# Scales from sums of squares on ScalarE, block products in layer 2 from batch 1, and two of W1's block sums on GpSimd

**Profile.** How to read it: one execution, slowest core, us unless ns; L and a number is a source line. 1 busy time by engine, 2 the same in 40 slices (tenths; PEclk the granted TensorE clock), 3 DMA queues, 4 the chain that set the end, 5 groups by cost and what they waited for, 6 DMA issues and landing times.

```text
span 1206.8 us, 26214 instructions
## 1 busy us (share of the span) xinstructions
PE 1200.5 (99%) x10280; PEld 1007.5 (83%) x10280; DVE 1063.2 (88%) x1401; ACT 767.4 (64%) x1027; POOL 4.5 (0%) x12
## 2 busy tenths in 40 slices
PE   9999999999999999999999999999999999999998
PEld 4456667778888888888888888888888888888887
DVE  7898888788989988899988989889899888999886
ACT  4666556576766667566765756767666675667653
POOL 0000000000000000000000000000000000000000
PEclk9999999999999999999999999999999999999999
DMA  7325522112131121211212022120301212012201
GB/s 312 107 70 222 219 83 71 36 36 71 36 106 36 35 70 50 90 35 35 71 68 70 35 72 67 35 70 35 104 35 35 70 44 95 35 35 70 71 36 36
DMA packets 38669, 87.66 MB, mean 73 GB/s; under 512 B 5856, under 2 KB 6112, under 8 KB 35680
## 3 DMA queue, kind: packets, MB, share of 16 engines
q1 hardware_dynamic: 37328, 78.41, 18.9%
q0 software_dynamic: 1152, 8.39, 1.9%
q10 hardware_dynamic: 144, 0.26, 0.1%
HBM read 70.27 MB, written 16.78 MB: 72 GB/s over the span
## 4 chain that ended last, share of the span: by engine, by line
PE 87%; DVE 3%; issue 1%; ACT 1%; DVEq 0%; ACTq 0%
PE banks L1677 14%; PE banks L1679 14%; PE banks L1678 14%; PE q_ps L1677 8%; PE q_ps L1679 8%; PE q_ps L1678 8%; PE out_ps L1679 7%; PE out_ps L1677 7%; PE out_ps L1678 7%; DVE h_ring L956 1%; ACT u L765 0%; DVE u L1269 0%; DVE w_sums L956 0%; DVE x_max L942 0%; DVE u L1157 0%
## 5 line engine op out<-in xcount | busy, mean ns | idle before, releaser
L1677 PE MATMUL banks<-x_hi,w_hi 128*128 128x256 f16 (+1 forms) x1704 | 467.0, 274 | 0.5 <-DVE u L1256 0.2
L1679 PE MATMUL banks<-x_hi,w_lo 128*128 128x256 f16 (+1 forms) x1704 | 467.0, 274 | 0.0
L1678 PE MATMUL banks<-x_lo,w_hi 128*128 128x256 f16 (+1 forms) x1704 | 467.0, 274 | 0.0
L956 DVE SCALAR_TENSOR_TENSOR h_ring<-u,scale,h_ring 128x1536 f16<-128x1536 f32 (+2 forms) x121 | 253.7, 2098 | 24.8 <-ACT h_ring L613 19.6
L733 ACT ACTIVATE kept<-banks 128x512 f32<-128x512 f32 x180 | 106.1, 589 | 165.0 <-PE banks L1679 165.0
L1677 PEld LDWEIGHTS banks<-x_hi,w_hi 128*128 128x128 f16 x1704 | 166.7, 98 | 29.8 <-ACT kept L733 1.0
L1678 PEld LDWEIGHTS banks<-x_lo,w_hi 128*128 128x128 f16 x1704 | 166.7, 98 | 27.1 <-issue 0.3
L1679 PEld LDWEIGHTS banks<-x_hi,w_lo 128*128 128x128 f16 x1704 | 166.7, 98 | 21.8
L765 ACT ACTIVATE u<-u,b_sb,undo 128x512 f32<-128x512 f32 x120 | 91.1, 806 | 101.2 <-DVE u L1269 101.2
L1677 PE MATMUL q_ps<-h_ring,w_hi 128*128 128x256 f16 (+1 forms) x504 | 144.2, 286 | 0.1
L1678 PE MATMUL q_ps<-h_ring,w_hi 128*128 128x256 f16 (+1 forms) x504 | 144.2, 286 | 0.0
(11 more groups left out here) (194 smaller groups left out, 2076.9 us busy)
## 6 DMA issues: line engine op xcount, KB each, us to landing
out_dram<-x_raw SPq DMA_DIRECT2D x62, 256.0 KB, 2.3
x_raw<-x_dram SPq DMA_DIRECT2D x60, 256.0 KB, 4.0
t_sum<-w2o_dram SPq DMA_DIRECT2D x26, 512.0 KB, 3.7
t_sum<-we_dram SPq DMA_DIRECT2D x26, 512.0 KB, 4.4
w_sums<-we_dram POOLq DMA_DIRECT2D x8, 1024.0 KB, 5.1
h_ring<-w_dram SPq DMA_DIRECT2D x5, 1024.0 KB, 8.9
e_raw<-we_dram SPq DMA_DIRECT2D x3, 1024.0 KB, 4.9
h_ring<-first_dram SPq DMA_DIRECT2D x2, 1024.0 KB, 5.8
```

The costliest lines, as they stand in the source:

```text
L956: return nc.vector.scalar_tensor_tensor(to, of, s, hi, ALU.mult, ALU.subtract)
L1677: nc.tensor.matmul(ps, hi, v_hi, start=start, stop=False, skip_group_check=True)
L1678: nc.tensor.matmul(ps, hi, v_lo, start=False, stop=False, skip_group_check=True)
L1679: return nc.tensor.matmul(ps, lo, v_hi, start=False, stop=stop, skip_group_check=True)
```

**Starting point.**

| what | value |
|---|---|
| median of 3 runs | 1208.23 us (1208.21 to 1208.39) |
| span of the profiled execution | 1206.8 us |
| TensorE matmul busy | 1200.5 us (99%) |
| VectorE busy | 1063.2 us (88%) |
| ScalarE busy | 767.4 us (64%) |
| GpSimd busy | 4.5 us (0%) |
| chain that ended last | TensorE 87%, VectorE 3%, ScalarE 1%, issue 1% |
| DMA | 87.66 MB, 73 GB/s on average |

**Task.**

```python
h = gelu(x[b] @ W1 + b1)                  # (512 x 512) @ (512 x 2048), exact gelu
shared = h @ W2 + b2                      # (512 x 2048) @ (2048 x 384)
expert = h @ We[i[b]] + be[i[b]]          # (512 x 2048) @ (2048 x 128)
out[b] = x[b] + concatenate([shared, expert], -1)
```

**Modification.** Batch 1's layer 2 takes the form that batch 2's had, and batch 2's takes the full form (PLAIN and FULL each go down by one). The scales of W2 and of all experts' weights no longer come from maxima, reduced on VectorE, but from sums of squares, accumulated by ScalarE; `root` then takes half of the exponent. W1's block sums for groups 2 and 3 are made on VectorE during batch 0, in the place where the raw weights already lie, and those for groups 0 and 1 on GpSimd. The load of batch 1's x waits until group 2's sums have been split. The experts are staged in a buffer of their own, in three portions. The warm-up of TensorE has 44 matmuls of 128 columns in place of 22 of 256.

```diff
-PLAIN = 2
-FULL = 3
-WARM = 22
+PLAIN = 1
+FULL = 2
+WARM = 44
...
 
-        s_sum = place(1, 1)
+        def s_sum(d):
+
+            return w1_raw(d) if d >= 2 else place(1, 1)
...
             def reload_w1(d):
                 if d > 0:
 
-                    sp.wait_ge(s_lo_done, d)
-                sp.dma_start(s_sum, w1[d]).then_inc(w1_reloaded, 16)
+                    sp.wait_ge(s_lo_done, s_order[d])
+                sp.dma_start(s_sum(d), w1[d]).then_inc(w1_reloaded, 16)
 
             def reload_w2(half):
 
                 if half == 0:
 
-                    sp.wait_ge(x_lo_done, 2 * OPS)
+                    sp.wait_ge(x_lo_done, P4 + 1)
                 else:
                     sp.wait_ge(w2_s_lo_done, 1)
                 sp.dma_start(w2_s_sum, w2p[half]).then_inc(w2_reloaded, 16)
@@ -496,38 +493,28 @@
...
-            sp.wait_ge(w1_lo_done, 3)
+            sp.wait_ge(s_lo_done, s_order[2] + 1)
             for k in range(KC):
                 load_x(1, 1, k)
 
             reload_w1(0)
             reload_w1(1)
             load_expert(1, 1, D)
-            reload_w1(2)
+            reload_w2(0)
             store(0, 0, 0)
             store(0, 0, 1)
             reload_x(2, 0, 0)
-            reload_w1(3)
+            reload_w2(1)
             store(0, 0, 2)
             reload_x(2, 0, 1)
             store(0, 0, 3)
             reload_x(2, 0, 2)
             reload_x(2, 0, 3)
-            load_expert(2, 0, 2 * D)
-            reload_w2(0)
-            reload_w2(1)
-            store(1, 1, 0)
-            store(1, 1, 1)
-            reload_x(3, 1, 0)
-            store(1, 1, 2)
-            reload_x(3, 1, 1)
-            store(1, 1, 3)
-            reload_x(3, 1, 2)
-            reload_x(3, 1, 3)
             e = sp.value_load(idx[0:1, FULL:FULL + 1], min_val=0, max_val=E - 1)
 
             sp.wait_ge(residual_done, FULL - 1)
-            load_bias(e, 1)
+            load_bias(e, 0)
+            full_batch(2, 0)
...
-            pool.wait_ge(w2_lo_done, D)
-
-            pool.wait_ge(e_loaded, 64)
-            for e in range(E):
-                if e > 1:
-                    pool.wait_ge(all_e_max_done, e - 1)
-                nc.gpsimd.dma_start(all_e_raw(e), we[e]).then_inc(all_e_loaded[e % 2], 16)
+            def add_s(d):
+
+                a11, a12, a22, a21 = (s_sum(d)[:, k * BLOCK:(k + 1) * BLOCK] for k in range(4))
+                base = 4 * s_order[d]
+                if d == 1:
+                    pool.wait_ge(w1_reloaded, 32)
+                else:
+
+                    pool.wait_ge(w1_lo_done, d + 1 if d > 0 else D + 1)
+                nc.gpsimd.tensor_tensor(a22, a21, a22, ALU.add).then_inc(s_added, 1)
+                pool.wait_ge(s_added, base + 1)
+                nc.gpsimd.tensor_tensor(a21, a11, a21, ALU.subtract).then_inc(s_added, 1)
+                pool.wait_ge(s_added, base + 2)
+                nc.gpsimd.tensor_tensor(a11, a22, a11, ALU.subtract).then_inc(s_added, 1)
+                pool.wait_ge(s_added, base + 3)
+                nc.gpsimd.tensor_tensor(a12, a12, a11, ALU.subtract).then_inc(s_added, 1)
+
+            def load_staged(*experts):
+
+                for e in experts:
+                    if e > 1:
+                        pool.wait_ge(all_e_squared, e - 1)
+                    nc.gpsimd.dma_start(e_stage[:, e % 2], we[e]).then_inc(all_e_loaded[e % 2], 16)
+
+            pool.wait_ge(e_loaded, 32)
+            load_staged(0, 1)
+            add_s(0)
+            load_staged(2, 3)
+            add_s(1)
+            load_staged(4, 5, 6, 7)
...
+            def square(to, of, junk):
+
+                with nc.allow_low_precision("a bound on the largest element"):
+                    return nc.scalar.activation(junk, of, ACT.Square, accum_out=to)
+
+            def w2_square(d):
+                act.wait_ge(w2_loaded[d], 16)
+                if d > 0:
+                    act.wait_ge(w2_squared, d)
+                square(w2_squares[:, d:d + 1], w2_raw(d), squares(C * SHARED)).then_inc(w2_squared, 1)
+
+            def e_square(b):
+                act.wait_ge(e_loaded, 32 * (b + 1))
+                if b == 0:
+                    act.wait_ge(w2_squared, D)
+                    junk = squares(HID)
+                else:
+                    act.wait_ge(w2_lo_done, 2)
+                    junk = w2_sums[:, 0].rearrange("p d k j c -> p (d k j c)").bitcast(BF16)[:, :HID]
+                square(e_squares[:, b:b + 1], e_raw[:, :, :].rearrange("p d n -> p (d n)"), junk).then_inc(e_squared, 1)
+
+            def all_e_square(e):
+                act.wait_ge(all_e_loaded[e % 2], 16 * (e // 2) + 16)
+                square(all_e_squares[:, e:e + 1], e_stage[:, e % 2], e_stage[:, e % 2]).then_inc(all_e_squared, 1)
+
             def s_split(d):
-                act.wait_ge(s_added, 4 * d + 4)
+                act.wait_ge(s_added, 4 * s_order[d] + 4)
+                if d == 0:
+                    act.wait_ge(e_squared, 1)
 
                 act.wait_ge(first_l1_done, C * d + C)
-                nc.scalar.activation(flat(w1_hi, d, 3, 4), s_sum, ACT.Copy,
+                nc.scalar.activation(flat(w1_hi, d, 3, 4), s_sum(d), ACT.Copy,
                                      scale=w1_scale[:, d:d + 1]).then_inc(s_hi_done, 1)
...
-            def batch(b, par, last=False, sums=False, w2_s=False):
+            def second_batch(b, par):
 
                 keep(b, 0, 0)
                 h_split(b - 1, 1 - par, 3)
-                if isinstance(b, int) and b == 1:
-                    w2_split(3)
-                    e_split(0, 3)
+                w2_split(3)
+                e_split(0, 3)
                 keep(b, 0, 1)
-                ht_split(b - 1, 1 - par, 3)
+                all_e_square(3)
                 keep(b, 0, 2)
-                if sums:
-                    s_split(1)
-                if w2_s:
-                    w2_s_split(0)
+                s_split(1)
+                e_square(1)
                 gelus(b, par, 0)
+                w2_s_split(0)
                 last_gelus(b, par, 0)
 
                 keep(b, 1, 0)
                 h_split(b, par, 0)
-                q_keep(b - 1, 1 - par)
                 keep(b, 1, 1)
                 e_split(b, 0)
                 e_split(b, 1)
+                all_e_square(4)
                 ht_split(b, par, 0)
                 keep(b, 1, 2)
-                if sums:
-                    s_split(2)
-                if w2_s:
-                    w2_s_split(1)
+                all_e_square(5)
                 gelus(b, par, 1)
+                w2_s_split(1)
                 last_gelus(b, par, 1)
 
                 keep(b, 2, 0)
+                all_e_square(6)
                 h_split(b, par, 1)
+                all_e_square(7)
                 e_split(b, 2)
                 e_split(b, 3)
                 keep(b, 2, 1)
                 residual(b, par)
...
-            for c in range(C):
-                first_gelu(2, c)
+            w2_square(0)
+            first_gelu(2, 0)
+            first_gelu(2, 1)
+            w2_square(1)
+            first_gelu(2, 2)
+            w2_square(2)
+            first_gelu(2, 3)
+            w2_square(3)
+            s_split(2)
+            first_gelu(3, 0)
             w2_split(0)
-            first_gelu(3, 0)
+            first_gelu(3, 1)
             w2_split(1)
-            first_gelu(3, 1)
+            e_square(0)
             first_gelu(3, 2)
             first_gelu(3, 3)
             e_split(0, 0)
             e_split(0, 1)
+            s_split(3)
             w1_split(0, 0, 3)
             w2_split(2)
+            all_e_square(0)
             residual(0, 0)
             h_split(0, 0, 2)
+            all_e_square(1)
             x_split(1, 1, P1)
             x_split(1, 1, P2)
             s_split(0)
             for i in (P6, P5, P7, P4, P3):
                 x_split(1, 1, i)
             e_split(0, 2)
-            batch(1, 1, sums=True)
-            batch(2, 0, w2_s=True)
+            all_e_square(2)
+            second_batch(1, 1)
+            full_batch(2, 0)
...
+            def root(of, step, base):
+
+
+                nc.vector.tensor_scalar(e_exps[:, :], of.bitcast(I32), EXP_MASK, None, ALU.bitwise_and).then_inc(step, 1)
+                dve.wait_ge(step, base + 1)
+                nc.vector.tensor_scalar(e_exps[:, :], e_exps[:, :], 0.5, HALF_EXP, ALU.mult, ALU.add).then_inc(step, 1)
+                dve.wait_ge(step, base + 2)
+                return e_exps[:, :]
...
-                    dve.wait_ge(w1_lo_done, D)
+                    dve.wait_ge(s_lo_done, s_order[3] + 1)
...
-            def batch(b, par, loads=None, sums=False, w2_s=False):
-
+            def second_batch(b, par):
 
                 c11(b, 0)
                 h_split(b - 1, 3, 1 - par)
-                if isinstance(b, int) and b == 1:
-                    w2_split(3)
-                    e_split(0, 3)
-                add_ht(b - 1, 3)
-                if w2_s:
-                    all_e_tops_of(7)
```

(188 more changed lines are left out.)

15 lines of the change are left out of this document (3 added, 12 removed).

**Estimate beforehand.** TensorE was taken to bound the kernel where the change acts. From 1208.2 us, 5.2 us for removed matmuls came off and 1.2 us of idle plus 0.8 us in batch 1 were added: 1205.0 us, range 1202.8 to 1209.0 us.

**Outcome.** New time over old: 1.0252, so slower.

The changed kernel took 1238.45 us (median of 4 runs, 1238.32 to 1239.66) against 1208.31 us (median of 4, one run more than in the table of before): 1.0252 times the time before, interval 1.0237 to 1.0266, so 30.1 us slower where 3.2 us faster was forecast.

The account below looks back on a forecast made before the run.

Parts of the forecast that it names:

- The removed matmuls: Layer 2, batches 1 and 2, four groups each: 48 fewer 256-column steps at 109 ns, 5.2 us saved, all on the path.
- That batch 1 costs 0.8 us more and has room on VectorE for the rest: Batch 1: ScalarE's squares ahead of bank-freeing copies and the all-expert total in TensorE's order cost 0.8 us; VectorE has room.
- TensorE's idle for the late splits of batch 1's x: Before batch 1: splits of x end 1 to 2 us later than 71.1 us, giving 1.2 us of TensorE idle.
- the longer queue on VectorE: Before batch 1: the x maximum and W1's group-0 split queue behind two splits and x's reload; splits 1 to 2 us later.
- ScalarE's squares: Batch 1: expert squares stand ahead of the copies that free TensorE's banks; part of the 0.8 us given back.
- The strongest way to the other side: Reloads of x and W1 land 6 us or more late, batch 1 and later hand-overs slip; the kernel takes about 1211 us.

**Why the prediction was wrong.**

The main cause of the slowdown of 30.1 us (1208.3 to 1238.4 us) is the making of W2's block sums, which the change moved from batch 2 into batch 1. With the two reloads of W2 issued earlier and nothing else changed the kernel took 1225.2 us; with VectorE's adds and splits for these sums cut to 8 elements as well (so that most of these sums was left out), 1217.2 us. Taken off in this order, 21.2 of the 30.1 us are theirs: 13.2 us for loads that came too late, 8.0 us for VectorE's work ahead of the operands and banks that it hands to TensorE. In batch 2 of the kernel before, the same work went with 0.05 us of TensorE's idle.

1. **The removed matmuls, 48 steps of 0.109 us or 5.2 us: right as far as it can be seen.** Batch 2 took 74.57 us against 77.23, 2.66 us less, where 24 of the 48 steps fall (2.6 us); batch 3 took 0.77 us less, with 12 steps (1.3 us) and a new idle time of 0.26 us in it. In batch 1 the gain of the last 12 is buried.

2. **That batch 1 costs 0.8 us more and has room on VectorE for the rest: this is the step that failed.** Batch 1 took 107.84 us against 79.05, 28.8 us more, of which 23.6 us were idle time of TensorE. The sum had no term for W2's block sums in batch 1, two loads of 1 MB and about 5 us of VectorE's adds and split for each. I argued only that the expert maxima leave VectorE, and room it did have: it stood idle for 3.03 and 10.27 us, waiting for the two loads. Behind the second of them came the add that frees TensorE's bank, and TensorE idled 7.17 us. The loads were late for their place in one queue: behind an expert's load that waits for a split, and behind stores that wait for results of batch 0. That queue and each engine ran in order, and each wait held up what stood behind it. I had not followed these loads at all.

3. **TensorE's idle for the late splits of batch 1's x, 1.2 us for splits 1 to 2 us late: mis-sized.** It was 1.81 and 2.38 us, 4.2 us, and the first two splits ended 4.9 us late (76.1 against 71.2 us). Some 2 us of that is the longer queue on VectorE, as forecast: with GpSimd's adds cut to 8 elements the splits ended at 73.2 us. The other 2.9 us come from these adds, which were given no price for VectorE. While they ran, a small operation of VectorE took 1.24 us and a pair of splits 2.69 us; with the adds cut they took 0.22 and 1.41 us. TensorE's work of batch 1 then started earlier, but with the W2 loads as late as they were this gave back only 2 us of the end (1236.5 us). The Trainium skill, SBUF — State Buffer, section "Who interferes with whom", says that a VectorE instruction with two SBUF inputs contends with a GpSimd instruction that reads SBUF; the slow split, with two inputs, agrees.

4. **ScalarE's squares: a small cost, and a wait that I hadn't listed.** With the squares of the eight experts on a sixteenth of their weights the kernel took 1234.7 us, 3.7 us less. The square of batch 1's own expert waits for that expert's load, and the gelus that free a bank stood behind it; moving it behind them was worth 1.7 us by the medians on top of the early reloads of W2 (1223.5 against 1225.2 us), with times that overlap.

5. **The strongest way to the other side had the right kind, but not the loads that cost most.** It named late reloads of x and of W1, and 1211 us. The x maximum ran at 59.06 us without a wait for its load. W1's reload for group 1 was late: GpSimd stood 10.28 us for it, VectorE split that group's sums at 96.86 us against 89.80 in the kernel before, and ScalarE waited 3.75 us for them ahead of the gelu that ended TensorE's idle time of 4.10 us. But most was lost to W2's two reloads, issued only at 93.41 and 126.78 us.

6. **The clock had no term.** After each of the four idle times of 4.10, 4.42, 7.17 and 2.90 us TensorE ran some 3 us at a granted 0.50 (1.2 GHz), with 256-column matmuls that started 0.21 us apart (103.60, 103.81, 104.03 us) against 0.11 us at 2.4 GHz (106.42, 106.53, 106.64 us). By these rows I estimate 1.5 us lost for each, 6 us in all. The Trainium skill, TensorE: Matmul & The Clock Gate, section "What's actually happening", names the same two levels and says that the idle state is the slow one; the trace agrees.

What stays open: with the reloads of W2 early, W2's sums and GpSimd's adds on 8 elements, the experts' squares on a sixteenth and the square of batch 1's expert behind the gelus, all together, the kernel took 1212.1 us, 5.1 us less than with the first two alone but still 3.4 us above the kernel before, and 8.6 us above what the removed matmuls promise. TensorE's idle was 5.9 us above that of before, most of it in batch 1, with 2.57 us behind the load of batch 1's expert; its busy time fell only 2.5 us, with a half-clock stretch in it. The end of that load took 8.4 us from its issue (87.12 to 95.47 us) beside two staged experts issued at 86.79 us; in the kernel before, which staged experts only after it, it took 5.2 us (85.65 to 90.80 us). What staging the experts early costs was not measured by itself. That an order of work exists in which batch 1 pays was not shown.

**What to carry to other kernels.**

When set-up work is moved to an earlier stage, follow each of its loads through the queue that issues it and each of its instructions through the in-order engine that runs it, and ask what stands behind them; what work leaves an engine says nothing on that. Where the bottleneck engine is 99% busy, a wait on a helper engine can land in full: VectorE stood 13.3 us for two loads here, and 13.2 us came back when they were issued earlier, the half clock after the stalls included. Work moved to an idle engine is to be priced for its neighbours as well as for itself.

**What the runs showed of the hardware.**

- GpSimd's four adds of 128x512 fp32 took 6.9 us (group 0) and 7.7 us (group 1) where VectorE takes 2.8 us (4 x 0.69), and slowed VectorE while they ran: a split of 1536 elements took 2.83 us against 1.81 and one of 512 elements 1.75 us against 0.75. Even tiny operations were hit (1.05 against 0.17 us).
- An idle time of 4.10, 4.42, 7.17 or 2.90 us was followed by some 3 us of TensorE at half clock; after those of 1.81, 2.38, 1.29 and 1.24 us in the same run its clock stayed at 1.00. In the run with early reloads alone the pair of 1.81 and 2.37 us was followed by a slow stretch too (mean clock 0.96 from 60 to 100 us).
- The 1 MB loads of W2 took 8.8 and 9.4 us to land beside staged experts in the changed kernel, and 5.4 us (median) when issued early. With GpSimd's adds small, the first of them took 13.0 us: the load of batch 1's expert and two staged experts were issued in the microsecond and a half around it.
